# Graph aggregation with int8 masks, two heads summed by DMA in every step, one Exp per step and half a set of head sums per step on TensorE

## What was changed

While the attention runs, GpSimd now loads the transposed adjacency in strips, compares it with zero and stores int8 masks in DRAM; the aggregation loads these, eight blocks at a time, in place of the f32 adjacency. The attention keeps only two turns of `p_hi` and `p_lo` instead of four, and ScalarE waits for a turn's transposes before it writes its slot again; the buffer `mean` goes, and memsets in `graph_rows` start later, after the normalisation's scalars. In the aggregation the DMAs add heads 2 and 3 in each of the first 28 steps, in three chains; VectorE adds nothing; one Exp covers all four heads; and the head sums on TensorE go in turns of two heads, each as two matmuls of 256 columns, one turn in each of these steps.

```diff
...
-                            sp.dma_start_transpose(kept[:, cols].rearrange("p (k n) -> p k n", n=P), natural[:, cols]
-                                                   ).then_inc(pT_loaded[q], 16)
+                            sp.dma_start_transpose(kept[:, cols].rearrange("p (k n) -> p k n", n=P),
+                                                   natural[:, q % TURN_SLOTS, :]).then_inc(pT_loaded[q], 16)
...
+            def load_strip(b, q):
...
+                ge(pool, flagged, STRIPS * b.number + q - 1)
+                hold(pool, held_store)
+                pool.dma_start(strip[:, q % 2, :], adjT_rows[b.number, :, q * STRIP:(q + 1) * STRIP]
+                               ).then_inc(strip_loaded[q % 2], 16)
...
+            def store_flags(b, q):
...
+                n = STRIPS // 2 * b.number + q // 2
+                pool.wait_ge(strip_loaded[q % 2], 16 * (n + 1))
+                ge(pool, flags_stored[q % 2], 16 * n)
+                hold(pool, held_store)
+                pool.tensor_scalar(flags[:, q % 2, :], strip[:, q % 2, :], 0.0, None, ALU.is_gt).then_inc(flagged, 1)
+                pool.wait_ge(flagged, STRIPS * b.number + q + 1)
+                hold(pool, held_store)
+                pool.dma_start(mask_rows[q * STRIP // MC:(q + 1) * STRIP // MC, :, b.number, :
+                                         ].rearrange("c p m -> p c m"),
+                               flags[:, q % 2, :].rearrange("p (c m) -> p c m", m=MC)).then_inc(flags_stored[q % 2], 16)
...
-                a = at(1)
+                b, a = at(0), at(1)
+                if b:
+                    load_strip(b, 0)
+                    for q in range(STRIPS):
+                        if q + 1 < STRIPS:
+                            load_strip(b, q + 1)
+                        store_flags(b, q)
...
-                        ge(act, pT_loaded[q], 32 * b.number)
-                        act.activation(p_hi[:, cols], scores[:, cols], ACT.Copy, scale=P_SCALE).then_inc(p_high, 1)
+                        ge(act, pT_loaded[(q - TURN_SLOTS) % TURNS], 32 * (b.number + (q >= TURN_SLOTS)))
+                        act.activation(p_hi[:, q % TURN_SLOTS, :], scores[:, cols], ACT.Copy, scale=P_SCALE).then_inc(p_high, 1)
...
-                        dve.scalar_tensor_tensor(out=p_lo[:, cols], in0=scores[:, cols], scalar=P_SCALE,
-                                                 in1=p_hi[:, cols], op0=ALU.mult, op1=ALU.subtract
+                        dve.scalar_tensor_tensor(out=p_lo[:, q % TURN_SLOTS, :], in0=scores[:, cols], scalar=P_SCALE,
+                                                 in1=p_hi[:, q % TURN_SLOTS, :], op0=ALU.mult, op1=ALU.subtract
...
         def _(pool):
+            pool.wait_ge(norm_step, 6)
             pool.memset(terms[:, :, :, ROWS_USED:PIECE_ROWS, :], 0.0).then_inc(filled, 1)
...
-    DMA_HEADS = (2, 3), (3,)
+    DMA_HEADS = 2, 3
-    DVE_HEAD = 2
-    DVE_ENDS = BLOCKS - 2
-    LINGER = 2
+    CHAINS = 3
+    LINGER = 3
+        mask_tile, mask_loaded, mask_dram = res["mask_tile"], res["mask_loaded"], res["mask_dram"]
-        partial = sb("partial", [P, 2, 2, MC])
+        partial = sb("partial", [P, CHAINS, 2, MC])
+        sumsT = sb("sumsT", [P, HALF])
-        psD = [ps(f"psD{i}", (P, 2 * MC)) for i in range(PAIRS)]
+        psD = ps("psD", (P, GH * MC))
+        dma_added = [sem(f"dma_added{i}") for i in range(CHAINS)]
...
-                while len(waiting) >= GH:
-                    turns[k].append(waiting[:GH])
-                    waiting = waiting[GH:]
-            waiting += [(BLOCKS + i, a) for i in range(2) for a in DMA_HEADS[i]]
-            waiting += [(BLOCKS + 2, DVE_HEAD)]
+                while len(waiting) >= 2:
+                    turns[k].append(waiting[:2])
+                    waiting = waiting[2:]
+            waiting += [(BLOCKS + i, a) for i in range(CHAINS) for a in DMA_HEADS]
...
-                turns[-1].append(waiting[:GH])
-                waiting = waiting[GH:]
-            assert all(k - unit[0] <= LINGER for k in range(BLOCKS - 1) for four in turns[k] for unit in four)
+                turns[-1].append(waiting[:2])
+                waiting = waiting[2:]
+            assert all(k - unit[0] <= LINGER for k in range(BLOCKS - 1) for two in turns[k] for unit in two)
...
-            for pair in range(AS, STEPS // 2):
-                chunk, _, k = at(2 * pair)
-                sp.wait_ge(masked, 2 * (pair - AS) + 2)
-                sp.dma_start(adj[:, pair % AS, :, :], adjT_view[chunk, :, k:k + 2, :]
-                             ).then_inc(adj_loaded[pair % AS], 16)
+            for i in range(MASK_SLOTS, STEPS // MASK_BLOCKS):
+                chunk, _, k = at(MASK_BLOCKS * i)
+                sp.wait_ge(masked, MASK_BLOCKS * (i - MASK_SLOTS + 1))
+                sp.dma_start(mask_tile[:, i % MASK_SLOTS, :, :], mask_dram[chunk, :, k:k + MASK_BLOCKS, :]
+                             ).then_inc(mask_loaded[i % MASK_SLOTS], 16)
...
-                heads = slice(DMA_HEADS[k % 2][0], GH)
-                total = partial[:, k % 2, DMA_HEADS[k % 2][0] - 2:, :]
+                chain = k % CHAINS
...
-                if k < 2:
+                if k < CHAINS:
...
-                    pool.dma_start(total, w[:, g % WS, heads, :]).then_inc(dma_added[k], 16)
+                    pool.dma_start(partial[:, chain, :, :], w[:, g % WS, DMA_HEADS[0]:GH, :]
+                                   ).then_inc(dma_added[chain], 16)
...
-                pool.wait_ge(dma_added[k % 2], dma_adds(g) - 16)
-                pool.dma_start(total, w[:, g % WS, heads, :], accum_op=ALU.add).then_inc(dma_added[k % 2], 16)
+                pool.wait_ge(dma_added[chain], dma_adds(g, chain) - 16)
+                pool.dma_start(partial[:, chain, :, :], w[:, g % WS, DMA_HEADS[0]:GH, :], accum_op=ALU.add
+                               ).then_inc(dma_added[chain], 16)
...
-                    act.wait_ge(dma_added[g % 2], dma_adds(g - WS))
-                    act.wait_ge(dve_added, dve_adds(g - WS))
+                    if (g - WS) % BLOCKS < DMA_ENDS:
+                        chain = (g - WS) % BLOCKS % CHAINS
+                        act.wait_ge(dma_added[chain], dma_adds(g - WS, chain))
...
-                for i in range(PAIRS):
-                    act.activation(w[:, slot, 2 * i:2 * i + 2, :], psD[i][:, :].rearrange("p (a m) -> p a m", a=2),
-                                   ACT.Exp, scale=res["neg_unit"][:, :]).then_inc(exped, 1)
+                act.activation(w[:, slot, :, :], psD[:, :].rearrange("p (a m) -> p a m", a=GH),
+                               ACT.Exp, scale=res["neg_unit"][:, :]).then_inc(exped, 1)
...
-                act.activation(outT[:, PAIRS, :], psR[:, :], ACT.Copy).then_inc(outT_copied, 1)
+                act.activation(sumsT[:, :], psR[:, 0:HALF], ACT.Copy).then_inc(outT_copied, 1)
...
-                slot, pair = g % WS, g // 2
-                dve.wait_ge(adj_loaded[pair % AS], 16 * (pair // AS + 1))
-                dve.wait_ge(exped, PAIRS * (g + 1))
+                slot, i = g % WS, g // MASK_BLOCKS
+                dve.wait_ge(mask_loaded[i % MASK_SLOTS], 16 * (i // MASK_SLOTS + 1))
+                dve.wait_ge(exped, g + 1)
...
-                                         in0=adj[:, pair % AS, g % 2, :].unsqueeze(1).broadcast_to([P, GH, MC]),
+                                         in0=mask_tile[:, i % MASK_SLOTS, g % MASK_BLOCKS, :
+                                                       ].unsqueeze(1).broadcast_to([P, GH, MC]),
...
-            def add(g):
...
-                q, k = divmod(g, BLOCKS)
-                total = partial[:, 1, DVE_HEAD - 2, :]
-                dve.wait_ge(masked, g + 1)
-                if k == 3:
-                    if q:
-                        dve.wait_ge(w_used, BLOCKS * q)
-                    dve.tensor_tensor(total, w[:, (g - 2) % WS, DVE_HEAD, :], w[:, g % WS, DVE_HEAD, :], ALU.add
-                                      ).then_inc(dve_added, 1)
-                    return
-                dve.wait_ge(dve_added, dve_adds(g) - 1)
-                dve.tensor_tensor(total, total, w[:, g % WS, DVE_HEAD, :], ALU.add).then_inc(dve_added, 1)
...
-                    pe.wait_ge(exped, PAIRS * g)
+                    pe.wait_ge(exped, g)
...
-                    mm = pe.matmul(psD[a // 2][:, a % 2 * MC:(a % 2 + 1) * MC], far[rows, group, k * P:(k + 1) * P],
+                    mm = pe.matmul(psD[:, a * MC:(a + 1) * MC], far[rows, group, k * P:(k + 1) * P],
...
-                for turn, four in enumerate(sums_at[k]):
-                    for c, (block_of, a) in enumerate(four):
-                        if block_of == BLOCKS + 2:
-                            pe.wait_ge(dve_added, dve_adds(g))
-                            source = partial[:, 1, DVE_HEAD - 2, :]
-                        elif block_of >= BLOCKS:
-                            pe.wait_ge(dma_added[block_of - BLOCKS], dma_adds(g))
```

(110 more changed lines are left out.)

## What the kernel has to compute

```python
def layer0(H, A, W_Q, W_K, W_V):              # x = x + layer0(relu(layernorm(x)), adj)
    scores = einsum('nd,md->nm', H @ W_Q, H @ W_K) * A / sqrt(512)
    return softmax(scores, axis=1) @ (H @ W_V)

def layer1(x, adj, kernels, attn_self, attn_neigh, biases):   # the same way, after layer0
    mask = (adj > 0).astype(x.dtype)
    for h in range(8):
        feats = x @ kernels[h]                # 4096 x 64
        diff = (feats @ attn_self[h])[:, None] - (feats @ attn_neigh[h])[None, :]
        dense = exp(-(diff * diff)) * mask
        dense = dense / (dense.sum(axis=1, keepdims=True) + EPS)
        outs.append(dense @ feats + biases[h])
    return relu(concatenate(outs, axis=-1))
```

## The kernel as it stood

| | |
|---|---|
| time, median of 3 (lowest to highest) | 3375.97 us (3375.93 to 3376.82) |
| the profiled execution: its own time, its span | 3378.08 us, 3376.5 us |
| TensorE, VectorE, ScalarE, GpSimd busy | 3159.5, 2094.2, 1518.1, 559.2 us |
| the attention from 1450 to 1600 us: TensorE busy, DMA share | 150.00 us, 0.44 |
| Exp of the aggregation, 128 x 1024 from PSUM, x1024 | mean 1111 ns |
| Exp of the attention, 128 x 4096, x32 | mean 3709 ns |
| mask of the aggregation, 128 x 2048 on VectorE, x512 | mean 2287 ns |
| VectorE adds into the partial sums, 128 x 512, x208 | mean 685 ns |
| accumulating DMAs of 512 and 256 KB, issue to landing | 5.6 and 5.8 us |

### One profiled run, no edit

The page is one execution under the profiler, slowest core; times in us unless marked ns, Lnnn a source line. Parts: engine busy times, 40 slices in busy tenths (PEclk is TensorE's granted clock), DMA queues, the critical chain, the costliest instruction groups (busy, mean ns, idle before and its releaser), DMA issues. The chain is left out here.

```text
span 3376.5 us, 45065 instructions
## 1 busy us (share of the span) xinstructions
PE 3159.5 (94%) x16524; PEld 1167.8 (35%) x16524; DVE 2094.2 (62%) x2531; ACT 1518.1 (45%) x1547; POOL 559.2 (17%) x694
## 2 busy tenths in 40 slices
PE   5887999999999999999797999999999999999998
PEld 2443444444444444444342222222222222222222
DVE  5884333333333333333357888988888889888887
ACT  2332111111111212211246777777777777777775
POOL 1221000000000000000242222222222222222222
PEclk8998999999999999999898999999999999999999
DMA  2223555444444544454325899999999999999987
GB/s 81 71 71 108 129 119 122 120 118 120 123 118 118 123 119 118 120 121 91 90 57 141 200 212 216 214 210 213 210 217 211 211 216 208 213 210 216 212 210 158
DMA packets 451143, 519.63 MB, mean 154 GB/s; under 512 B 287360, under 2 KB 287360, under 8 KB 451008
## 3 DMA queue, kind: packets, MB, share of 16 engines
q1 hardware_dynamic: 375152, 299.43, 32.8%
q0 software_dynamic: 75856, 218.40, 32.3%
HBM read 249.30 MB, written 25.17 MB: 81 GB/s over the span
## 5 line engine op out<-in xcount | busy, mean ns | idle before, releaser
L1107 ACT ACTIVATE w_w<-w_psD,neg_unit 128x1024 f32<-128x1024 f32 x1024 | 1085.2, 1111 | 416.1 <-PE w_psD L1212 329.9
L1133 DVE SCALAR_TENSOR_TENSOR w_w<-adj_tile,w_w 128x2048 f32<-128x2048 f32 x512 | 1159.8, 2287 | 83.0 <-ACT w_w L1107 82.0
L1226 PE MATMUL w_psO<-w_w,feats 128*64 128x512 f32 x4096 | 993.6, 606 | 0.0
L541 PE MATMUL a_psS<-hT_hi,a_gT 128*128 128x512 f16 x2048 | 617.5, 380 | 18.5 <-DMA a_gT<-g_dram 11.7
L574 ACT ACTIVATE a_scores<-a_scores,a_neg_max 128x4096 f32<-128x4096 f32 x32 | 118.7, 3709 | 1057.9 <-DVE a_neg_max L610 1057.9
L1078 POOL DMA_DIRECT2D w_partial<-w_w x416 | 356.7, 859 | 945.3 <-DMA w_partial<-w_w 719.8
L604 DVE CUSTOM_DVE_ANT_0 a_scores<-a_psS,a_adj,a_row_scale 128x512 f32<-128x512 f32 x256 | 192.2, 751 | 399.1 <-PE a_psS L541 332.2
L541 PE MATMUL a_psS<-hT_lo,a_gT 128*128 128x512 f16 x1024 | 389.5, 380 | 0.0
L552 PE MATMUL a_psU<-v_hi,a_pT_lo 128*128 128x512 f16 x1024 | 388.1, 379 | 0.0
L552 PE MATMUL a_psU<-v_lo,a_pT_hi 128*128 128x512 f16 x1024 | 388.1, 379 | 0.0
L552 PE MATMUL a_psU<-v_hi,a_pT_hi 128*128 128x512 f16 x1024 | 388.1, 379 | 0.0
(11 more groups left out here) (174 smaller groups left out, 1964.4 us busy)
## 6 DMA issues: line engine op xcount, KB each, us to landing
adj_tile<-adjT SPq DMA_DIRECT2D x256, 512.0 KB, 5.3
w_partial<-w_w POOLq DMA_DIRECT2D x224, 512.0 KB, 5.6
a_adj<-adj SPq DMA_DIRECT2D x128, 512.0 KB, 3.6
w_partial<-w_w POOLq DMA_DIRECT2D x224, 256.0 KB, 5.8
q_xin<-x SPq DMA_DIRECT2D x32, 256.0 KB, 2.6
g_dram<-q_gT POOLq DMA_DIRECT2D x32, 256.0 KB, 2.3
a_gT<-g_dram SPq DMA_DIRECT2D x32, 256.0 KB, 3.8
a_x_in<-x POOLq DMA_DIRECT2D x32, 256.0 KB, 4.1
```

Source lines behind the costliest of these rows:

```text
L541: mm = pe.matmul(psS[c % 2][:, :], gT[:, b.parity, g, t * P:(t + 1) * P], res[hT][:, t, c * TPC:(c + 1) * TPC, :], start=(i == 0), stop=(i ...
L1107: act.activation(w[:, slot, 2 * i:2 * i + 2, :], psD[i][:, :].rearrange("p (a m) -> p a m", a=2), ACT.Exp, scale=res["neg_unit"][:, :]).th ...
L1133: dve.scalar_tensor_tensor(out=w[:, slot, :, :], in0=adj[:, pair % AS, g % 2, :].unsqueeze(1).broadcast_to([P, GH, MC]), scalar=0.0, in1=w ...
L1226: mm = pe.matmul(psO[pair][F * i:F * i + F, :], feats[:, k, F * head:F * head + F], w[:, slot, 2 * pair + i, :], start=(k == 0), stop=(k = ...
```

## On the chip

Faster: a run takes 1.2% less time than it did.

| | before | after |
|---|---|---|
| time, median of 4 (lowest to highest) | 3375.95 us (3375.77 to 3376.82) | 3335.09 us (3334.53 to 3335.54) |
| ratio to before, 95% interval | | 0.9878 (0.9861 to 0.9895) |
| span of the profiled execution | 3376.5 us | 3333.0 us |
| TensorE, VectorE, ScalarE, GpSimd busy | 3159.5, 2094.2, 1518.1, 559.2 us | 3191.4, 1975.8, 1445.6, 1082.0 us |

The kernel became 41 us faster. First the aggregation's busy times after, as in the earlier trace rows: the stretch, then PE, PEld, DVE, ACT and POOL busy with their instructions, the granted clock, DMA share and GB/s.

The account below looks back on a forecast made before the run. TensorE was taken to bound every aggregation step; parts of 94.1 us against 98.0 save 62 us in 16 parts, with perhaps 2 us more at the attention's borders, giving 3315 us, range 3270 to 3385.

Parts of the forecast that it names:

- The step: Aggregation: each step, with half the sums' columns (0.57 us), takes 2.77 us of TensorE; one Exp over 2048 elements takes 1.98 us.
- The loop of one Exp and the distances: Aggregation: one Exp with distances and handover takes about 2.6 us per step and falls behind TensorE.
- What sets the length of a pair of steps: Aggregation: with sums spread over the steps, TensorE at 2.77 us per step sets the pace, ahead of the Exp loop.
- The saving per part: Aggregation: a part of 32 steps takes 94.1 us against 98.0, so 16 parts save 62 us.
- Turning back: Aggregation: turning results back on TensorE adds 1.8 us to each part of 32 steps.
- The attention: Attention: mask making on GpSimd, its loads and the two-slot exponentials should hide, with perhaps 2 us more at the borders.
- DMA: Aggregation: 28 adds of 2.76 us, 6.7 us of masks and 5.4 us for x1 and output, 89.3 us a part.
- The rival in which DMA saturates: Aggregation: two-head adds saturate DMA, adding steps take 3.15 us, ScalarE stalls, about 3460 us; chance of slower 0.20.

## Afterwards

### Why the forecast of the mechanism held and its size did not

The main cause of the measured 41 us: in the kernel before, steps with head sums were bound by TensorE (3.19 us) and steps without them by the loop of Exps and distances (2.70 us, TensorE idle for 0.44 us). A half turn of sums in each step lets TensorE set every step at 2.76 us, without idle time. The kernel before with this spreading alone took 3318.3 us against 3375; with the spreading undone in the kernel after, and two Exps again, the aggregation took 1541.6 us, as before the change (1541.1). So the cause is shown from both sides.

- **The step.** Forecast was 2.77 us, with 0.57 us for a half turn and 1.98 us for an Exp of 2048 elements. Measured: 2.76, 0.57 and 1.97 us. The loop of one Exp and the distances, forecast at about 2.6 us, took 2.55 in the kernel before with one Exp (2401.97 to 2404.52). This held.
- **What sets the length of a pair of steps.** Forecast: TensorE everywhere. Measured in the trace after: 1489.49 of 1500 us busy. With two Exps put back into the changed kernel the time stayed at 3335.3 us, so the shorter Exp had no part in it once the sums were spread; in the kernel before it was worth 26 us by itself (3349.0 us). The two remedies meet the same idle time, and their gains don't add.
- **The saving per part, the first term that was mis-sized.** The forecast set 94.1 us for a part after against 98.0 before and saved 62 us in 16 parts. It gave no working for the 98.0; 16 of them are 1568 us, 27 more than the 1541.1 us from the first distances to the last. From the end of one part to the end of the next it was 96.57 us before and 93.41 us after, so both were too long, the old one by 1.4 and the new one by 0.7 us, and 3.16 us per part were left. This follows from the steps: 14 x 5.89 = 82.5 us before; 28 x 2.764 and four turnings back of 0.49 us, 79.35 us, after; some 14.1 us for the closing steps in both. Turning back cost next to nothing before, because it fell into the steps where TensorE was idle; after, it costs its full 1.96 us, and the forecast had 1.8. Sixteen parts give 50.6 us, the trace 52.1 (the first part has no turning back).
- **The attention, the second.** Forecast: the mask making and the two-slot exponentials hide, 2 us at the borders. The aggregation began 8.0 us later. In the first block ScalarE waits 5.28 and 1.47 us for transposes before it may write a slot again, and TensorE's wait for the score buffer grew from 6.78 to 13.32 us: a pipeline that is filling has nothing to hide behind. Then the blocks drift by another 0.12 us each, 3.6 us. TensorE's weight loads wait 10.8 us for VectorE's reading of the scores from 400 to 1640 us, against 4.9 before, which is of that size; no run puts the four slots back or takes the mask making out by itself, so how the 8.0 us divide between the two, and what drives the drift, stays open. Once the pipeline is full the forecast was nearly right: TensorE was busy 149.76 of 150 us.
- **DMA.** Forecast: 89.3 us of a part, just below TensorE. Measured: a DMA share of 0.88, 82 us of 93.4. The queue of the adds, now in issues of 512 KB, moves a megabyte in 4.9 us of all engines (82.2% of 1480 us over 249.21 MB); with 512 and 256 KB mixed, before, it took 5.3. These sizes count a byte once: an add of 512 KB reads 128 x 1024 f32. The rival in which DMA saturates and adding steps take 3.15 us did not come. By the forecast's own terms it would have cost 28 x 16 x 0.38 = 170 us and given some 3485 us rather than 3460, and either lies outside the stated range, which ended at 3385, although a slower kernel was given a chance of 0.20.
- **What the rest of the change brought.** Nothing to the aggregation: with the sums bunched and two Exps it is as long as before in spite of three chains, int8 masks and no adds on VectorE. With the sums spread it is 1482.4 us for the kernel before with half turns, and 1482.5 for the changed one with two chains. So the third chain costs 6.5 us there (1489.0 us with three). The kernel before with half turns alone is 17 us faster than the changed one, 15.9 by the spans: 8.8 us ahead of the aggregation, 6.6 us in it, which is what the third chain's extra sums cost, and 0.5 behind it.
- **What the parts of the miss add up to.** The saving in the aggregation was 10 us too high and the cost of the attention 6 us too low; both errors point the same way, so the 41 us measured, against 61 forecast, owe little to luck.

Spreading has a price of its own on TensorE. Two half turns in one step take 1.00 us and one takes 0.57 us, so each group of sums costs 0.14 us beyond its columns, and 14 more groups per part cost 2 us. The Trainium skill's page TensorEngine Tiling (Array Packing), in Key Properties, says that changing the tiling mode drains the engine; the 0.14 us that come once per group, whatever its length, agree with it, and no run here tests the drain by itself. The same section has tiles running matmuls in parallel; in the kernel before, eight of the sums' f32 matmuls of 512 columns took 1.00 us, 0.125 us each, where the attention's f16 matmuls of 512 columns on the whole array start some 0.215 us apart (1592.57, 1592.78, 1593.00), which agrees.

### What to carry to other kernels

Where two kinds of step alternate and another engine binds each, split the heavy work so that every step carries half: the gain is the idle time of the light steps, and moving the same matmuls by one step is enough to win or lose it (27 us here). Try the scheduling edit alone before the changes that seem to make room for it; here the kernel with all of them was 17 us slower than with the scheduling edit alone. Measure a repeated part between two equal marks in the trace, and look separately at the first block of a pipeline when a buffer gets smaller.

### What the runs showed of the hardware that I had not expected

- DMA adds of the same size landed later when more of them were in flight: 512 KB in 5.3 us with two chains and in 6.9 us with three. Before, where adds of 512 and 256 KB ran in turn in two chains, the smaller ones landed no sooner, in 5.8 against 5.6 us.
- GpSimd seems able to hold up VectorE for a whole instruction. Before, as the second layer's rows begin, VectorE's operation over 32 elements took as long as GpSimd's memset that ran beside it:

```profile
1644.44 6.07 DVE L720 TENSOR_SCALAR g_var<-moments 128x32 f32<-128x32 f32 x1 [7.42 <-PEq L456]
```

```profile
1644.40 6.07 POOL L777 MEMSET terms<- 128x7168 f16 x1 [7.50 <-POOLq L456]
```

After, with the memset started later, it took 0.18 us:

```profile
1652.92 0.18 DVE L758 TENSOR_SCALAR g_var<-moments 128x32 f32<-128x32 f32 x1 [4.72 <-PEq L461]
```

All three kernels with the early memset show 6.07 us or more there, all five with the later one 0.18. The Trainium skill's GPSIMD Engine Reference, in Key points, says that GpSimd shares its SBUF interfaces with VectorE and that they contend when VectorE's instruction runs in a 2-port mode or has two SBUF inputs; the trace agrees, with 6.07 against 0.18 us. The operation has one tensor as input; which mode it ran in, no run here shows.

The wait that delays the memset brought little by itself in this trace. From the start of the stage to its first projection it is 10.6 us before (1644.4 to 1655.0) and 10.4 us after (1652.9 to 1663.3), because TensorE then waits for the load of `g_wk`, which was hidden behind the slow operation before; it lands 8.6 us after its issue, against 6.8 before:

```profile
1662.44 1.12 PE L797 MATMUL g_psT<-ident,g_h 128*128 128x128 f32 x4 [4.51 <-DMA g_wk<-wk]
```

From the last weighted mean to the first projection it is 18.5 us instead of 21.2 us. Of these 2.7 us, 2.5 lie ahead of the stage's start; their cause was not separated.
